# All 128 rows for two small matmuls, and one copy for dt and C, in a Macaron Mamba block on one core

### Which function is being tuned?

```python
def attn(x, W_z, W_params, conv_w, W_dt, b_dt, A_log, D, W_out):     # E=256, N=16, R=64, K=4
    z = x @ W_z.T
    params = x @ W_params.T                    # R + 2N = 96 columns
    dt_unproj = params[..., :R]
    C_proj = params[..., R + N:]
    dt = softplus(dt_unproj @ W_dt.T + b_dt)
    u = silu(causal_depthwise_conv(x, conv_w))
    A = -exp(A_log)
    A_tilde = exp(dt[..., None] * A)
    B_tilde = (A_tilde - 1) / (A + 1e-10)      # dt where |A| < 1e-5
    h = scan(h * A_tilde + B_tilde * u)        # over the 1024 steps, u and dt one step late
    y = einsum('bln,blen->ble', C_proj, h)
    return ((y + u * D) * silu(z)) @ W_out.T

x = x + 0.5 * ffn(layernorm(x))                # (silu(x Wg) * (x Wu)) Wd, HIDDEN=768
x = x + attn(layernorm(x))
x = x + 0.5 * ffn(layernorm(x))
```

### What does the change do?

C moves from rows 96 to 111 of the parameter tile to rows 64 to 79, next to dt, and the row of ones moves from row 64 to row 96. One ScalarE copy of 80 rows takes the place of two of 16 and 64 rows. The dt and rm matmuls read all 128 rows of params, with two weight tiles, wdt_t and wrm_t, that hold zeros where a row isn't used. Both tiles and rows 64 to 127 of params are set to zero at the start, and the load of b_dt comes last but one in the queue, behind a wait for these memsets.

```diff
--- before.py
+++ after.py
@@ -62,7 +62,7 @@
 GATE_SCALE = 1.0 / (XS * Q)
 H_SCALE = 0.5 / (XS * Q)
 OUT_SCALE = 1.0 / Q
-C_ROW = 96
+C_ROW, ONE_ROW = 64, 96
 PROWS = C_ROW + N
 
 
@@ -438,7 +438,7 @@
         wd_t = sb("wd_t", [P, HM, E])
         wz_t = sb("wz_t", [P, EH, E])
         wp_t = sb("wp_t", [P, EH, PROWS])
-        wdt_t = sb("wdt_t", [P, E])
+        wdt_t, wrm_t = sb("wdt_t", [P, E]), sb("wrm_t", [P, E])
         wo_t = sb("wo_t", [P, EH, E])
         taps = sb("taps", [P, EH, KW])
         tap_diag = sb("tap_diag", [P, EH, KW, P])
@@ -558,11 +558,12 @@
                 (wp_t[:, :, 0:R], W_params[:, 0:R].rearrange("(k p) m -> p k m", p=P)),
                 (wp_t[:, :, C_ROW:C_ROW + N], W_params[:, R + N:R + 2 * N].rearrange("(k p) m -> p k m", p=P)),
                 (wdt_t[0:R, :], W_dt),
-                (wdt_t[R:R + 1, :], b_dt.rearrange("(o e) -> o e", o=1)),
                 (wz_t[:], W_z.rearrange("(k p) e -> p k e", p=P)),
                 (wo_t[:], W_out.rearrange("(k p) e -> p k e", p=P)),
             ):
                 sp.dma_start(dst, src).then_inc(w_landed, 16)
+            sp.wait_ge(s_pads, 1)
+            sp.dma_start(wdt_t[ONE_ROW:ONE_ROW + 1, :], b_dt.rearrange("(o e) -> o e", o=1)).then_inc(w_landed, 16)
             with nc.allow_non_contiguous_dma(reason="256 numbers, one to a partition"):
                 for h in range(EH):
                     sp.dma_start(d_skip[:, h:h + 1], D.rearrange("(h p o) -> h p o", p=P, o=1)[h]).then_inc(w_landed, 16)
@@ -718,15 +719,14 @@
 
                     wait(pe, "free", ("pm", bt, c))
                     dst = take(ev)
-                    pe.matmul(dst[:], wdt_t[0:R + 1, h * P:(h + 1) * P], params[0:R + 1, c * CH:(c + 1) * CH],
+                    pe.matmul(dst[:], wdt_t[:, h * P:(h + 1) * P], params[:, c * CH:(c + 1) * CH],
                               start=True, stop=True).then_inc(done(ev), 1)
                 elif kind == "rm":
                     _, bt, h, c = ev
                     hold(pe, s_kept, 1)
                     wait(pe, "free", ("pm", bt, c))
                     dst = take(ev)
-                    pe.matmul(dst[:], wdt_t[C_ROW:C_ROW + N, h * P:(h + 1) * P],
-                              params[C_ROW:C_ROW + N, c * CH:(c + 1) * CH],
+                    pe.matmul(dst[:], wrm_t[:, h * P:(h + 1) * P], params[:, c * CH:(c + 1) * CH],
                               start=True, stop=True).then_inc(done(ev), 1)
 
 
@@ -866,8 +866,7 @@
                     wait(act, "ready", ("rm", bt - 1, EH - 1, c))
                     wait(act, f"c_out{c}", ("cw", bt - 1, c))
                     t = slice(c * CH, (c + 1) * CH)
-                    nc.scalar.activation(params[C_ROW:C_ROW + N, t], bank(job)[C_ROW:C_ROW + N, :], ACT.Copy)
-                    nc.scalar.activation(params[0:R, t], bank(job)[0:R, :], ACT.Copy).then_inc(freed(job), 1)
+                    nc.scalar.activation(params[0:PROWS, t], bank(job)[0:PROWS, :], ACT.Copy).then_inc(freed(job), 1)
                 elif kind == "da":
                     load("natural_log_exp_and_others")
                     _, bt, h, c = ev
@@ -1019,11 +1018,12 @@
                 ins.then_inc(w_set, 1)
                 dve.wait_ge(w_set, own)
 
-            for t in (wp_t[:, :, R:C_ROW], xt[:, :, 0:KW - 1], u[0][:, :, 0:1], u[1][:, :, 0:1]):
+            for t in (wdt_t[R:P, :], wrm_t[:], xt[:, :, 0:KW - 1], u[0][:, :, 0:1], u[1][:, :, 0:1]):
                 nc.vector.memset(t, 0.0)
             nc.vector.memset(minus_half[:], -0.5)
             nc.vector.memset(eps[:], EPS)
-            nc.vector.memset(params[R:R + 1, :], 1.0).then_inc(s_pads, 1)
+            then(nc.vector.memset(params[R:P, :], 0.0))
+            nc.vector.memset(params[ONE_ROW:ONE_ROW + 1, :], 1.0).then_inc(s_pads, 1)
             then(nc.vector.memset(inv_a_u, 0.0))
             then(nc.vector.memset(ones[:], 1.0))
             dve.wait_ge(s_exp, 1)
@@ -1046,7 +1046,7 @@
             dve.wait_ge(s_flag, 2)
             nc.vector.tensor_copy(flag[:], flag_f).then_inc(s_flag, 1)
             dve.wait_ge(s_turned, 1)
-            nc.vector.tensor_copy(wdt_t[C_ROW:C_ROW + N, :], du_bank[C_ROW:C_ROW + N, 0:E]).then_inc(s_kept, 1)
+            nc.vector.tensor_copy(wrm_t[C_ROW:C_ROW + N, :], du_bank[C_ROW:C_ROW + N, 0:E]).then_inc(s_kept, 1)
             dve.wait_ge(s_flag, 3)
             n_tiny = dve.value_load(flag[0:1, 0:1])
```

### Where does the old version spend its time?

How to read it: one execution, slowest core, us unless ns; L and a number is a source line. 1 busy time by engine, 2 the same in 40 slices (tenths; PEclk the granted TensorE clock), 3 DMA queues, 4 the chain that set the end, 5 groups by cost and what they waited for, 6 DMA issues and landing times. The chain is left out here.

```text
span 2455.6 us, 28769 instructions
## 1 busy us (share of the span) xinstructions
PE 2258.3 (92%) x9220; PEld 1359.8 (55%) x9220; DVE 2282.8 (93%) x2454; ACT 2030.5 (83%) x2926; POOL 2073.5 (84%) x1286
## 2 busy tenths in 40 slices
PE   6977999999999999999999999999999999999578
PEld 3443656556565555656556565655656555565346
DVE  2599999999999999999999999999999999999993
ACT  4888888988888797988989888898888889898662
POOL 1588988989898898889989898898988889899873
PEclk9997999999999899999999899999999999999789
DMA  2122433434343343434434243343434334333221
GB/s 68 49 78 59 135 130 129 138 126 139 106 154 130 120 139 112 145 116 142 140 122 146 100 149 130 129 138 129 138 106 151 131 129 138 122 129 114 84 65 39
DMA packets 112027, 291.21 MB, mean 119 GB/s; under 512 B 11201, under 2 KB 45314, under 8 KB 111874
## 3 DMA queue, kind: packets, MB, share of 16 engines
q1 hardware_dynamic: 111874, 289.35, 35.7%
HBM read 271.49 MB, written 17.83 MB: 118 GB/s over the span
## 5 line engine op out<-in xcount | busy, mean ns | idle before, releaser
L996 POOL TENSOR_TENSOR acc<-acc,ring 128x1024 f32<-128x1024 f32 x512 | 1209.5, 2362 | 146.7 <-DVE ring L1178 134.2
L1142 DVE TENSOR_TENSOR_SCAN g_bank<-du_bank,ring 128x1024 f32<-128x1024 f32 (+1 forms) x512 | 1100.6, 2155 | 7.3 <-ACT du_bank L903 0.5
L674 PE MATMUL work<-wd_t,hid 128*128 128x256 f32 x3072 | 697.7, 386 | 37.1 <-DVE hid L1099 35.5
L1178 DVE SCALAR_TENSOR_TENSOR ring<-g_bank,inv_a,ring 128x1024 f32<-128x1024 f32 (+1 forms) x576 | 664.6, 1159 | 11.4
L674 PEld LDWEIGHTS work<-wd_t,hid 128*128 128x128 f32 x3072 | 590.0, 193 | 153.4 <-DVE hid L1099 43.6
L921 ACT ACTIVATE ring<-dt,a_coef 128x1024 f32<-128x1024 f32 (+1 forms) x576 | 577.4, 1047 | 7.0 <-DVE g_bank L1142 4.1
L742 ACT ACT_TABLE_LOAD x289 | 370.8, 1283 | 5.1
L662 PE MATMUL work<-xt_hi,wu_t 128*128 128x512 f16 x768 | 304.9, 397 | 26.9 <-ACT xt_lo L793 14.4
L662 PE MATMUL work<-xt_hi,wg_t 128*128 128x512 f16 x768 | 299.7, 390 | 29.4 <-ACT sil L806 14.5
L662 PE MATMUL work<-xt_lo,wu_t 128*128 128x512 f16 x768 | 304.3, 396 | 0.0
L662 PE MATMUL work<-xt_lo,wg_t 128*128 128x512 f16 x768 | 298.8, 389 | 0.0
(11 more groups left out here) (96 smaller groups left out, 2797.9 us busy)
## 6 DMA issues: line engine op xcount, KB each, us to landing
ring<-c_rows SPq DMA_DIRECT2D x448, 512.0 KB, 3.6
ring<-c_rows SPq DMA_DIRECT2D x64, 256.0 KB, 3.1
x_in<-L_attn_x SPq DMA_DIRECT2D x30, 512.0 KB, 5.4
out<-x_fin SPq DMA_DIRECT2D x30, 512.0 KB, 5.2
c_rows<-params SPq DMA_DIRECT2D x32, 32.0 KB, 3.0
x_fin<-L_attn_x SPq DMA_DIRECT2D x2, 512.0 KB, 4.4
out<-x_in SPq DMA_DIRECT2D x2, 512.0 KB, 2.9
ring<-L_ffn_w_gate SPq DMA_DIRECT2D x1, 768.0 KB, 5.8
```

What stands on the lines that cost most here:

```text
L674: last = pe.matmul(dst[:, j * E:(j + 1) * E], hid[:, K.unit[f, bt, c, m] % HIDS, t:t + P], wd_t[:, m, :], start=(m == 0), stop=(m == HM - 1))
L996: nc.gpsimd.tensor_tensor(v, v, shaped(bt, cg[:, K.number[ev[1:]] % TERMS, :]), ALU.add).then_inc(S["summed"], 1)
L1142: scan = nc.vector.tensor_tensor_scan(g, du_h, d_h, first[0], ALU.add, ALU.mult)
L1178: nc.vector.scalar_tensor_tensor(v, g, inv_a[:, h, s:s + 1], c_row, ALU.mult, ALU.mult).then_inc(S["weighted"], 1)
```

### How fast was the old version?

| | before |
|---|---|
| time, median of 3 runs | 2453.26 us (2450.96 to 2454.65) |
| profiled execution: time / span | 2457.36 us / 2455.6 us |
| mean granted TensorE clock | 0.956 |
| VectorE (DVE) busy | 2282.8 us (93%) |
| TensorE (PE) busy | 2258.3 us (92%) |
| GpSimd (POOL) busy | 2073.5 us (84%) |
| ScalarE (ACT) busy | 2030.5 us (83%) |
| VectorE busy, 150 to 2350 us | 2145.29 of 2200 us |
| TensorE's mean granted clock, 150 to 2350 us | 0.95 |

### Did it help?

Change in run time: +0.76%.

The changed kernel takes 2472.03 us (median, 2469.90 to 2473.46) against 2453.30 us for the kernel before: a ratio of 1.0076 with a 95% interval of 1.0060 to 1.0092. It is slower by 18.7 us. The profiled execution of the kernel before was 4 us above its median (2457.36 us), so the two traces differ by less, 2469.0 against 2455.6 us of span.

What follows compares the result with a forecast made beforehand. The prediction took VectorE, busy 2145.29 of 2200 us, as the limit. From 2453 us it took 10 for waits, 1 for the ScalarE copy and 1 for filling and draining, giving 2441 us, within 2428 to 2453 us.

Steps and rivals of the forecast that it cites:

- That VectorE is the limit and its own work stays as it is: Between 150 and 2350 us VectorE is busy 2145.29 of 2200 us; at most 55 us can be won, from its waits.
- That few rows are what lets the clock fall behind rm: Behind the 16-row rm matmuls TensorE counts as idle and its clock halves; 128 rows, zeros among them, keep it up.
- That VectorE's waits for TensorE shrink by 10 us: Between 150 and 2350 us, about 40% of VectorE's 24.4 us of waits for TensorE (16.7 + 7.7) comes back.
- the larger term of the forecast: VectorE's 16.7 us wait for the feed-forward's first matmuls, counted with 7.7 us for rm among the waits to shrink.
- That one ScalarE copy less gives 1 us: Dropping the second copy frees 19 us of ScalarE, which is 83% busy and mostly ahead; 1 us gained, in the fill.
- That the half-clock stretches of filling and draining give 1 us: While the pipeline fills and drains, half-clock stretches, some untouched by the change, give 1 to 2 us; 1 in the sum.
- That the longer memsets run while VectorE waits for its first input: At the start, the longer memsets fall into VectorE's wait for its first input and cost nothing.
- The strongest counter-case named: TensorE's clock falls anyway (zero rows don't count or another source), arrivals reorder, about 2460 us; chance of slower 0.08.

### Why was the prediction wrong?

The forecast was 2441 us, about 12 us faster; measured were 2472 us, 18.7 us slower than 2453.3 us. The main cause: with 128 rows the rm matmuls keep TensorE's clock up, TensorE therefore gets ahead, stands idle for 4.72 us ahead of the second feed-forward's down-projection in each steady batch, and its clock falls there instead, in front of matmuls that VectorE waits for. With only the rm matmul returned to 16 rows the kernel took 2456.8 us. With the idle time filled by 128-row matmuls it took 2446.1 us.

- **That VectorE is the limit and its own work stays as it is: nearly right.** Between two like steps 12 steady batches apart its busy time is 1702.2 us before and 1707.7 us after, and the span of these batches grew by 15.7 us. Most of the loss, 10.2 us, is waiting for TensorE (23.7 us before, 33.9 us after). Another 4.5 us is one VectorE instruction that got longer on average (acc<-u,d_skip,acc, 1736 to 1829 ns). Where it overlaps GpSimd's step on the accumulator, it ends 0.54 to 0.56 us behind that step in both kernels. So most of what the vanished wait for rm gave (6.7 us in these batches) came back as length of this instruction. The kernel with the idle time filled has the same length (1826 ns) and is the fastest, so it is not what makes the changed kernel slow.
- **That few rows are what lets the clock fall behind rm: right.** The rm matmul went from 756 to 604 ns. With its 16 rows back the clock fell to 0.73 in the 5 us behind it, with TensorE busy in all of them. A filler of 16 matmuls with 16 rows each in TensorE's idle time was followed by a clock of 0.50, the same filler with 128 rows by 1.00.
- **That VectorE's waits for TensorE shrink by 10 us: this is the step that failed.** Between 150 and 2350 us they grew, from 31.3 to 40.6 us. The wait for rm did go (7.7 us to under 1 us), but the one for the feed-forward's first matmuls, the larger term of the forecast, did not shrink (16.7 to 18.5 us), and the forecast left out the one for the down-projection, 6.9 us before. It also took the rest of TensorE's schedule as fixed. In one steady batch of the kernel before, the half-clock stretch behind rm had held TensorE back until about 2 us before the hidden product of the second feed-forward came from VectorE; TensorE waited 1.66 us and ran the down-projection in 5.45 us. Without that stretch TensorE came some 3 us earlier, and could not use that time, since VectorE makes the product at its own pace. The idle time grew to 4.72 us, the clock fell to 0.50 in it, and the down-projection took 7.88 us. VectorE's wait for it went from 6.9 to 22.1 us between 150 and 2350 us. A steady batch without delay takes 144.3 us. Before, the wait for rm lengthened two of 12 (to 147.4 us) and the one for the down-projection five (to between 145.7 and 146.0 us); after, the one for the down-projection lengthens all 12, to 146.8 us.
- **That one ScalarE copy less gives 1 us: not seen.** With the copy split in two again the kernel took 2472.0 us, as without the split. ScalarE's 19 us were off the critical path.
- **That the half-clock stretches of filling and draining give 1 us: too small for filling.** The second batch became 5.2 us shorter (145.3 to 140.0 us), with a clock of 0.80 in place of 0.68 from 200 to 250 us. With the rm matmul back at 16 rows it took 146.4 us. Draining gave 0.5 us.
- **That the longer memsets run while VectorE waits for its first input: wrong, about 2 us.** The first piece of x had landed by about 6 us, and VectorE's first layernorm began at 11.88 us before and at 14.15 us after, 6.0 and 6.7 us behind its last setup step, in a stall that ends with nothing the profile shows. The first layernorm follows the setup: the last setup step starts at 5.48 us before and at 7.02 us after. With the two long memsets on GpSimd they began at 6.00 and 12.63 us, and 1.1 of the 1.5 us won were left at the first copy of du. The kernel with 16-row rm matmuls, which keeps this start, is 2.9 us slower than the kernel before. Why the stall itself varies from 6.0 to 6.7 us is open.
- **The strongest counter-case named was half right.** It allowed a slower end at 2460 us with the clock falling anyway, because rows of zeros may not count or the lull has another source. Rows of zeros do count here; what fell was the clock at a second place, through the idle time that the first repair made.

The page "TensorE: Matmul & The Clock Gate" of the Trainium skill (section "Why this matters for your kernels") warns of idle gaps between bursts of matmuls, since they bring the clock back to half. The traces agree: in the idle time of 4.72 us the clock fell to 0.50, in one of 1.66 us it did not. Idle time is not needed for a fall, though: with 16-row matmuls in it and TensorE busy throughout, the clock fell to 0.50 as well.

### What carries over to other kernels?

When a change makes an engine that is not the limit faster, follow it to its next wait for the engine that is. The time won becomes idle time there. On TensorE that can cost the clock in front of the work that the limiting engine needs next, as the 4.72 us did here. Before removing a half-clock stretch, list the places where TensorE already waits (here the 27.8 us ahead of the down-projection, up to 3.3 us at a time) and ask which of them grow. Here the 128-row rm matmuls paid only together with a filler: 128-row rm matmuls alone took 2472.0 us, with a 128-row filler in the new idle time 2446.1 us, and nothing done 2453.3 us.

### What did the runs show of the hardware?

- Matmuls that read 16 rows did not hold the full clock, although TensorE was busy throughout. 16 fp16 matmuls of 16 x 512, back to back for 3.85 us, ended in a window of 2 us with a clock of 0.76, the next had 0.50, and TensorE was busy in 2.00 of 2.00 us of both; with 128 rows the clock stayed at 1.00. For rm, the added rows were multiplied by zeros and still held the clock.
- A matmul instruction of 16 rows is about as long as one of 128 rows: the shortest rm matmul with 16 rows took 587 ns in the kernel before, the shortest with 128 rows 592 ns in the kernel after.
- VectorE's stall of 5.97 to 7.03 us behind its setup, before its main program begins, shows in every kernel here and ends with nothing that the profile shows. The first layernorm step behind it starts later when the setup ends later (11.88, 12.63 and 14.15 us for last setup steps at 5.48, 6.00 and 7.02 us).
- Where VectorE's acc<-u,d_skip,acc overlaps GpSimd's acc<-acc,ring, it ends 0.54 to 0.56 us behind it: the same VectorE instruction took 2.35 us in most batches and 0.87 us where GpSimd had already finished. What links the two was not tested.
